# Probabilities of the new keys turned for two heads at once, and value sums closed by 32-row matmuls

### What does this kernel compute?

```python
q, k, v = (einsum(x, W).reshape(bsz, 32, heads, 128) for ...)   # 32 query heads, 8 key heads
q, k = rope(rmsnorm(q)), rope(rmsnorm(k))
k_all = concat([k_cache[block_table], k])      # 512 cached keys and 32 new ones
v_all = concat([v_cache[block_table], v])
scores = where(valid, einsum('bqhd,bkhd->bhqk', q, k_all) * SCALE, -1e30)
probs = softmax(scores)
o = einsum('bhqk,bkhd->bqhd', probs, v_all)
x = x + einsum('bse,de->bsd', o, Wo)
```

### Which lines change?

The probabilities of two steps now lie side by side in one row of the buffer, `[keys | new | new | keys]`, so that the 2 x 32 new keys are adjacent. There are four such slots where there were three. Every second step transposes the 64 new columns at once, and ScalarE copies the two halves of the result to the rows of their sequence, in an unpadded buffer. The value sum of a step is left open after its four blocks of cached keys (counted by `weighed`). A step later, or in the same even step, a matmul over only the 32 rows of the sequence closes it (`weigh_new`). As before, a float32 matmul is issued as two passes. The order on TensorE in an even step is: scores, four transposes, `weigh_new(i-2)`, `weigh(i-1)`, `weigh_new(i-1)`; in an odd step: scores, five transposes, `weigh(i-1)`. The copy of the turned cached keys follows the two small copies in an odd step.

```diff
-    sm = sb("sm", [P, 3, KEYS + S])
+    sm = sb("sm", [P, 2, 2 * (KEYS + S)])
+    keys_at = lambda i: (0, KEYS + 2 * S)[i % 2]
+    new_at = lambda i: KEYS + S * (i % 2)
...
-    ptn = sb("ptn", [P, 2, TB, P])
+    ptn = sb("ptn", [P, 2, P])
...
         def turn_probs(i):
             pe.wait_ge(scaled, i + 1)
-            if i:
-                pe.wait_ge(pt_ready, i)
-            else:
+            if i >= 2:
+                pe.wait_ge(pt_ready, i - 1)
+            if i == 0:
                 pe.wait_ge(v_ready, NU - NR)
             for c in range(KC):
-                pe.transpose(pT[i % 2][:, P * c:P * (c + 1)], sm[:, i % 3, P * c:P * (c + 1)], m.ident[:])
-            pe.transpose(pN, sm[:, i % 3, KEYS:], m.ident[:]).then_inc(p_turned, 1)
+                last = pe.transpose(pT[i % 2][:, P * c:P * (c + 1)], sm_keys(i)[:, P * c:P * (c + 1)], m.ident[:])
+            if i % 2:
+                if i >= 3:
+                    pe.wait_ge(ptn_ready, i // 2)
+                last = pe.transpose(pN, sm[:, i // 2 % 2, KEYS:KEYS + 2 * S], m.ident[:])
+            last.then_inc(p_turned, 1)
...
         def weigh(i):
...
             for c in range(KC):
-                pe.matmul(out, vg[:, b % 2, c, D * g:D * (g + 1)], pt[:, j, P * c:P * (c + 1)],
-                          start=(c == 0), stop=False)
-            pe.matmul(out, vn[:, b // TB, D * g:D * (g + 1)], ptn[:, j, b % TB], start=False,
+                last = pe.matmul(out_of(i), vg[:, b % 2, c, D * g:D * (g + 1)], pt[:, i % 2, P * c:P * (c + 1)],
+                                 start=(c == 0), stop=False)
+            last.then_inc(weighed, 1)
+
+        def weigh_new(i):
+            b, g = divmod(i, HK)
+            pe.wait_ge(ptn_ready, i // 2 + 1)
+            rows = slice(S * (b % TB), S * (b % TB + 1))
+            pe.matmul(out_of(i), vn[rows, b // TB, D * g:D * (g + 1)], ptn[rows, i % 2], start=False,
                       stop=True).then_inc(pv_done, 1)
...
             turn_probs(i)
-            if i:
+            if i % 2:
+                weigh(i - 1)
+            elif i:
+                weigh_new(i - 2)
                 weigh(i - 1)
+                weigh_new(i - 1)
...
+        weigh_new(STEPS - 2)
         weigh(STEPS - 1)
+        weigh_new(STEPS - 1)
...
         def leave_probs(i):
-            b, j = i // HK % TB, i % 2
+            rows = slice(S * (i // HK % TB), S * (i // HK % TB + 1))
             act.wait_ge(p_turned, i + 1)
+            if i % 2:
+                if i >= 3:
+                    act.wait_ge(pv_done, i - 1)
+                act.activation(ptn[rows, 0], pN[0:S], ACT.Copy)
+                act.activation(ptn[rows, 1], pN[S:2 * S], ACT.Copy).then_inc(ptn_ready, 1)
             if i >= 2:
-                act.wait_ge(pv_done, i - 1)
-            act.activation(pt[:, j], pT[j][:], ACT.Copy)
-            act.activation(ptn[S * b:S * (b + 1), j, b], pN, ACT.Copy).then_inc(pt_ready, 1)
+                act.wait_ge(weighed, i - 1)
+            act.activation(pt[:, i % 2], pT[i % 2][:], ACT.Copy).then_inc(pt_ready, 1)
```

More of the change, by code:

```diff
@@ L674, in phase_main @@
     fmax = sb("fmax", [P, 2, HK])
-    sm = sb("sm", [P, 3, KEYS + S])
+    sm = sb("sm", [P, 2, 2 * (KEYS + S)])
+    keys_at = lambda i: (0, KEYS + 2 * S)[i % 2]
+    new_at = lambda i: KEYS + S * (i % 2)
+    sm_of = lambda i: sm[:, i // 2 % 2, (KEYS + S) * (i % 2):(KEYS + S) * (i % 2 + 1)]
+    sm_keys = lambda i: sm[:, i // 2 % 2, keys_at(i):keys_at(i) + KEYS]
+    sm_new = lambda i: sm[:, i // 2 % 2, new_at(i):new_at(i) + S]
     mx = sb("mx", [P, 3])
@@ L688, in phase_main @@
     pK = bank[6][:, HK * S:HK * S + NH * P]
-    pF, pN = bank[6][:, 0:HK * S].rearrange("p (g s) -> p g s", s=S), bank[7][0:S, 0:P]
+    pF, pN = bank[6][:, 0:HK * S].rearrange("p (g s) -> p g s", s=S), bank[7][0:2 * S, 0:P]
     pJ = [bank[i][:].rearrange("p (g d) -> p g d", g=GH) for i in (2, 3, 4)]
@@ L703, in phase_main @@
         "new_turned", "new_out", "mask_ready", "scored", "maxed", "nm_ready", "probs_ready"))
+    ptn_ready, weighed = sem("ptn_ready"), sem("weighed")
     rden_ready, scaled, p_turned, pt_ready, pv_done, ot_ready = (sem(n) for n in (
@@ L781, in root @@
             pool.tensor_tensor(rstd[:, n % 2], ssq[:, n % 2], power[:], ALU.pow).then_inc(rstd_ready, 1)
-        pool.memset(ptn[:], 0.0).then_inc(cleared, 1)
         pool.memset(power[:], -0.5).then_inc(cleared, 1)
-        pool.wait_ge(cleared, 2)
+        pool.wait_ge(cleared, 1)
         for t in range(NT):
@@ L888, in turn_probs @@
             pe.wait_ge(scaled, i + 1)
-            if i:
-                pe.wait_ge(pt_ready, i)
-            else:
+            if i >= 2:
+                pe.wait_ge(pt_ready, i - 1)
+            if i == 0:
                 pe.wait_ge(v_ready, NU - NR)
             for c in range(KC):
-                pe.transpose(pT[i % 2][:, P * c:P * (c + 1)], sm[:, i % 3, P * c:P * (c + 1)], m.ident[:])
-            pe.transpose(pN, sm[:, i % 3, KEYS:], m.ident[:]).then_inc(p_turned, 1)
+                last = pe.transpose(pT[i % 2][:, P * c:P * (c + 1)], sm_keys(i)[:, P * c:P * (c + 1)], m.ident[:])
[4 more added lines that the diff above has]
+            last.then_inc(p_turned, 1)
+        out_of = lambda i: pO[i // GH % 2][:, P * (i % GH):P * (i % GH + 1)]
         def weigh(i):
             b, g = divmod(i, HK)
-            half, j = i // GH, i % 2
-            out = pO[half % 2][:, P * (g % GH):P * (g % GH + 1)]
             pe.wait_ge(pt_ready, i + 1)
[L902 to L905, removed]
+            if i % GH == 0 and i // GH >= 2:
+                pe.wait_ge(ot_ready, i // GH - 1)
             if g == 0:
@@ L1005, in exps @@
                 act.wait_ge(rden_ready, i - 3)
-            act.activation(sm[:, i % 3], sm[:, i % 3], ACT.Exp, bias=nm[:, i % 3:i % 3 + 1], scale=SCALE,
+            act.activation(sm_of(i), sm_of(i), ACT.Exp, bias=nm[:, i % 3:i % 3 + 1], scale=SCALE,
                            accum_out=den[:, i % 4:i % 4 + 1]).then_inc(probs_ready, 1)
         def leave_probs(i):
-            b, j = i // HK % TB, i % 2
+            rows = slice(S * (i // HK % TB), S * (i // HK % TB + 1))
             act.wait_ge(p_turned, i + 1)
+            if i % 2:
[3 more added lines that the diff above has]
+                act.activation(ptn[rows, 1], pN[S:2 * S], ACT.Copy).then_inc(ptn_ready, 1)
             if i >= 2:
-                act.wait_ge(pv_done, i - 1)
-            act.activation(pt[:, j], pT[j][:], ACT.Copy)
-            act.activation(ptn[S * b:S * (b + 1), j, b], pN, ACT.Copy).then_inc(pt_ready, 1)
-        act.wait_ge(cleared, 2)
+                act.wait_ge(weighed, i - 1)
+            act.activation(pt[:, i % 2], pT[i % 2][:], ACT.Copy).then_inc(pt_ready, 1)
+        act.wait_ge(cleared, 1)
         for r in range(NR + 2):
@@ L1082, in maxes @@
                 dve.wait_ge(p_turned, i - 2)
-            dve.tensor_tensor_reduce(out=sm[:, j, 0:KEYS], in0=pS[i % 2][:], in1=mask[:, b % 2], scale=1.0,
+            dve.tensor_tensor_reduce(out=sm_keys(i), in0=pS[i % 2][:], in1=mask[:, b % 2], scale=1.0,
                                      scalar=fmax[:, b % 2, g:g + 1], op0=ALU.add, op1=ALU.max,
                                      accum_out=mx[:, j:j + 1]).then_inc(maxed, 1)
-            dve.tensor_copy(sm[:, j, KEYS:], fr[:, b % 2, g])
+            dve.tensor_copy(sm_new(i), fr[:, b % 2, g])
             dve.wait_ge(maxed, i + 1)
@@ L1090, in scale @@
         def scale(i):
-            j, d = i % 3, i % 4
+            d = i % 4
             dve.wait_ge(probs_ready, i + 1)
@@ L1094, in scale @@
             dve.wait_ge(rden_ready, i + 1)
-            dve.tensor_scalar(sm[:, j], sm[:, j], rden[:, d:d + 1], None, ALU.mult).then_inc(scaled, 1)
+            dve.tensor_scalar(sm_of(i), sm_of(i), rden[:, d:d + 1], None, ALU.mult).then_inc(scaled, 1)
         def leave_out(half):
```

### What did one profiled run look like?

The page is one execution under the profiler, slowest core; times in us unless marked ns, Lnnn a source line. Parts: engine busy times, 40 slices in busy tenths (PEclk is TensorE's granted clock), DMA queues, the critical chain, the costliest instruction groups (busy, mean ns, idle before and its releaser), DMA issues.

```text
span 387.8 us, 6232 instructions; the slowest of 8 cores (382.4 to 387.8 us)
## 1 busy us (share of the span) xinstructions
PE 365.9 (94%) x2098; PEld 246.4 (64%) x2098; DVE 195.6 (50%) x581; ACT 185.1 (48%) x544; POOL 150.5 (39%) x270
## 2 busy tenths in 40 slices
PE   8737987999999999999999999999999999999995
PEld 3315744744445444587787777787777778777773
DVE  5833336444645541766676767776766762002001
ACT  5112003648787983465666566565756663000000
POOL 5681616436675443468263634527071000000000
PEclk9885898999999999999999999999999999999998
DMA  7768998948999707042607060322429595000000
GB/s 157 194 140 219 210 202 286 262 146 253 305 310 305 284 1 218 2 145 74 217 1 217 3 188 32 115 104 66 153 73 286 208 309 213 0 0 27 2 0 27
DMA packets 22809, 57.68 MB, mean 149 GB/s; under 512 B 3225, under 2 KB 12250, under 8 KB 20218
## 3 DMA queue, kind: packets, MB, share of 16 engines
q1 hardware_dynamic: 16714, 37.80, 34.3%
q0 software_dynamic: 5600, 19.43, 15.4%
q10 hardware_dynamic: 464, 0.06, 0.1%
HBM read 56.68 MB, written 0.61 MB: 148 GB/s over the span
## 4 chain that ended last, share of the span: by engine, by line
PE 58%; DVE 1%; issue 0%; ACT 0%
PE bank L909 15%; PE bank L923 14%; PE bank L885 14%; PE bank L894 7%; PE bank L911 4%; PE bank L895 2%; PE bank L865 1%; PE bank L931 1%; PE bank L873 0%; ACT sm_t L1006 0%; DVE sm_t L1083 0%; DVE x L1110 0%; DVE new_v L1063 0%; DVE sm_t L1095 0%; DVE rope L1071 0%
## 5 line engine op out<-in xcount | busy, mean ns | idle before, releaser
L839 PE MATMUL bank<-wqkv,keys 128*128 128x512 f32 x160 | 73.4, 602 | 1.5 <-DMA wqkv<-in_wqkv 1.5
L1006 ACT ACTIVATE sm_t<-sm_t,nm_t 128x544 f32<-128x544 f32 x64 | 47.9, 749 | 48.1 <-DVE nm_t L1088 47.1
L909 PE MATMUL bank<-pt_t,wqkv 128*128 128x128 f32 x512 | 67.7, 275 | 0.0
L885 PE MATMUL bank<-keys,q 128*128 128x512 f32 x128 | 66.2, 600 | 0.0
L772 POOL COPY keys<-wqkv 128x256 f32 x112 | 43.1, 434 | 57.7 <-issue 57.7
L909 PEld LDWEIGHTS bank<-pt_t,wqkv 128*128 128x128 f32 x512 | 62.2, 192 | 0.8
L1014 ACT ACTIVATE pt_t<-bank 128x512 f32<-128x512 f32 x64 | 37.7, 588 | 42.7 <-PE bank L895 41.9
L923 PE MATMUL bank<-wqkv,q 128*128 128x512 f32 x128 | 55.6, 595 | 0.0
L894 PEld LDWEIGHTS bank<-ident,sm_t 128*128 128x128 f32 x256 | 31.7, 141 | 34.2 <-issue 24.7
L839 PEld LDWEIGHTS bank<-wqkv,keys 128*128 128x128 f32 x160 | 29.3, 194 | 31.6 <-issue 29.8
L923 PEld LDWEIGHTS bank<-wqkv,q 128*128 128x128 f32 x128 | 39.3, 309 | 15.7 <-DVE q L1101 0.8
(11 more groups left out here) (158 smaller groups left out, 459.4 us busy)
## 6 DMA issues: line engine op xcount, KB each, us to landing
wqkv<-in_wqkv SPq DMA_DIRECT2D x12, 1024.0 KB, 14.9
wqkv<-in_k_pages SPq DMA_DIRECT2D x8, 1024.0 KB
wqkv<-in_wo SPq DMA_DIRECT2D x8, 1024.0 KB, 12.9
q<-kpad SPq DMA_DIRECT2D x4, 576.0 KB, 10.3
wqkv<-kpad SPq DMA_DIRECT2D x4, 576.0 KB, 11.9
wqkv<-in_wb_t SPq DMA_DIRECT2D x1, 1024.0 KB, 8.2
keys<-in_xr SPq DMA_DIRECT2D x1, 512.0 KB, 6.0
new_k<-in_x SPq DMA_DIRECT2D x1, 512.0 KB, 11.0
```

The source lines that it names most:

```text
L839: last = pe.matmul(pJ[u % len(pJ)].rearrange("p g d -> p (g d)"), x[:, c], weights[:, n % W_RING, c], start=(c == 0), stop=(c == LC - 1))
L885: pe.matmul(pS[i % 2][:], q_of(b, g), kg[b % K_RING][:, :, g], start=True, stop=True).then_inc(scored, 1)
L909: pe.matmul(out, vg[:, b % 2, c, D * g:D * (g + 1)], pt[:, j, P * c:P * (c + 1)], start=(c == 0), stop=False)
L1006: act.activation(sm[:, i % 3], sm[:, i % 3], ACT.Exp, bias=nm[:, i % 3:i % 3 + 1], scale=SCALE, accum_out=den[:, i % 4:i % 4 + 1]).then_in ...
```

### How fast was the old version?

| | us |
|---|---|
| median of 3 runs | 389.96 (387.51 to 390.77) |
| profiled execution, its own time | 389.85 |
| span of its slowest core (cores: 382.4 to 387.8) | 387.8 |
| TensorE busy | 365.9 (94%) |
| VectorE busy | 195.6 (50%) |
| ScalarE busy | 185.1 (48%) |
| GpSimd busy | 150.5 (39%) |

### What did the forecast say?

The prediction took TensorE to bound the attention steps, VectorE close behind. 64 closings x 0.23 us is 14.7, less 3.5 for 32 removed transposes, or 11 us more: 400.5 us, range 388 to 409.

### What happened to the run time?

Change in run time: +5.2%.

The changed kernel takes 410.17 us (median of 4 runs, 408.82 to 412.49) beside 390.37 us (387.51 to 391.85) for the kernel before: ratio 1.0523, 95% interval 1.0445 to 1.0601. The forecast was 400.5 us with a range of 388 to 409, so the direction was right and the loss, 19.8 us, about twice the 10.5 forecast. The granted clock doesn't explain it: in the profiled executions the cores' means are 0.967 to 0.977 before and 0.971 to 0.982 after.

What follows compares the result with a forecast made beforehand.

Steps and rivals of the forecast that it cites:

- TensorE sets the pace, and that the closings lie on its path: Attention steps: TensorE's operations start back to back, VectorE close behind; the closing matmuls' extra 11 us is all on the path.
- 32 rows need a switch like the one seen at the new keys' scores: Closing matmuls over 32 rows between full ones: pay the array's shape change seen at matmuls into 32 output rows.
- a matmul that reads fewer rows needs no switch: Rival at the closings: transposes' saving remains, 388.5 us, or 386.5 if the softmax loop follows fully; no own chance given.
- a trip costs 0.23 us: Each closing matmul: 0.10 us gap, 0.11 exposed load, own first load 0.11; estimated 0.2 to 0.3, summed as 0.23.
- all 64 closings stand alone: Attention steps: every closing matmul stands alone between full ones and pays the switch, 64 x 0.23 or 14.7 us.
- VectorE and ScalarE would take back most of the transposes' saving: Softmax loop in the steps: has hardly room to follow a faster TensorE, leaving about 1 us of 3.5 if nothing else happened.

### Why the loss was foreseen and its size was not

**Main cause.** The matmul that closes a value sum now runs over 32 rows, between matmuls over 128. TensorE leaves its 128-row shape for it and comes back, 64 times, at about 0.39 us each: twice a gap of some 0.08 us, and twice a weight load of 0.11 us that nothing hides. With closings over 128 rows in the changed kernel (its sums then take in terms of other sequences, so it serves for measuring alone) the time was 388.17 us, no different from before (ratio 1.0003); with 32-row closings alone put into the kernel before it was 409.65 us, as slow as the changed kernel's 410.17.

**That TensorE sets the pace, and that the closings lie on its path: right.** The attention steps grew from 163.5 to 181.7 us on every core, 18.2 of the 19.8 us that the kernel lost.

**That 32 rows need a switch like the one seen at the new keys' scores: right.** The forecast took it from the only matmuls of the steps that used a part of the array, those that take the scores of the new keys into 32 output rows. Its rival, that a matmul that reads fewer rows needs no switch (388.5 us), fell. The Trainium skill, "TensorEngine Tiling (Array Packing)", Key Properties, says that a change of the tiling mode, not just of the tile, drains TensorE. This trace agrees, and gives the price: 0.09 us of nothing on the way in and 0.08 us on the way out.

**That a trip costs 0.23 us: wrong, and this is the step that failed.** It costs 0.39: 0.09 us of nothing before the small matmul, 0.11 for its own first load, 0.08 of nothing behind it, 0.11 for the next full load. The forecast read a price at the new keys' scores. It counted the gap before them (0.10) and the exposed load of the full matmul behind (0.11), and named the small matmul's own first load (0.11). These three make 0.32, more than its own estimate of 0.2 to 0.3 us, and yet the sum took 0.23. With 0.32 the forecast would have been 64 x 0.32 - 3.5 = 17 us more, about 407 instead of 400.5.

The fourth piece, the gap on the way out, was missed. The row of the new keys' scores lumps 16 passes together, and they overlap: one after another at 0.11 us they would take 1.75 us, and the next full load starts 0.57 us after the first of them. So their price can't be read from that row. A narrow window in the same trace of the kernel before, core 1, would have shown the gap:

```profile
250.93 0.27 PE L865 MATMUL bank<-q,new_k 128*32 128x128 f32 x1
251.13 0.30 PEld L885 LDWEIGHTS bank<-keys,q 128*128 128x128 f32 x2 [0.20 <-issue]
```

The last pass starts at 250.93, its 128 columns should be in by 251.04, and the load starts 0.09 us later.

With the measured price, 0.386 us to one digit more, the sum for the steps is: 62 closings in them x 0.386 = 23.9, less 32 transposes x 0.11 = 3.5, less 7 x 0.2 = 1.4, or 19.0 us. The 7 are places where the new keys' scores follow a closing directly and share its switch; the forecast had all 64 closings stand alone. Measured: 18.2. Of the 0.8 between them, 0.3 lies at 7 places where a transpose of the new keys' scores follows the closing and is held up by 0.06 us instead of 0.10, 0.1 is the way back of the last closing, behind the stretch, and 0.4 are waits at the first steps that only the kernel before has.

**That it is the trip, not the matmul: shown by putting two closings into one trip.** With both 32-row matmuls of a pair adjacent the kernel took 396.68 us, the steps 171.5 instead of 181.7. That is 10.2 us less for 31 trips fewer, 0.33 each. It falls short of 0.39 mostly because the small matmuls no longer stand beside the new keys' scores, and no switch is shared there: 7 x 0.2 = 1.4 us, and with it a trip is 0.37.

**That VectorE and ScalarE would take back most of the transposes' saving: right, and in size.** The forecast let the softmax loop, VectorE's maxima and scaling and ScalarE's exponentials, leave about 1 us of the 3.5. With closings over 128 rows the steps gained 1.35. The forecast gave no working for its 1 us, so that the size came out so near is in part luck. In that kernel a sequence takes 21.04 us, where TensorE's own operations need 21.17 (the kernel before) - 4 x 0.11 = 20.73, and VectorE waits for nothing but ScalarE. In the two kernels with 32-row closings, where TensorE is slower than that loop, the same paired transposes save 3.7 us (185.4 against 181.7). So the saving is real on its engine, and the loop leaves about a third of it.

### What carries over to other kernels?

Cutting a matmul's contraction to 32 rows saved no TensorE time here, where its 128 moving columns stayed the same (a further one beside its like cost 0.22 us, as a full one does). Standing alone between full-array matmuls it added a trip: two gaps and two weight loads in the open, 0.39 us, more than the 0.22 us of the matmul itself. Running it over the full height, with zeros as padding as in the kernel before, was the cheaper way (388.17 us against 410.17); where partial matmuls are wanted, putting two next to each other took back 10.2 us of the steps. And where a price is read from a group of passes, open a narrow window at both of its ends, count all four pieces, and put their sum into the forecast.

### What did the runs show of the hardware that was not expected?

- A 32-row matmul inside its own stretch costs what a full one costs: with two of them adjacent, four passes take from 273.82 to the next load at 274.45, of which 0.22 us is the second pair.
- Writing 32 output rows in a transpose makes no trip: in the kernel before the transpose into 32 rows stands with no gap between full operations (it starts at 257.80 and the next at 257.91), while before the matmuls into 32 rows TensorE stands still for 0.10 us.
- The softmax loop of VectorE and ScalarE had a period close to TensorE's own: a sequence took 21.04 us where the loop held TensorE up (closings over 128 rows) and 21.17 in the kernel before. The 94% of TensorE and 50% of VectorE on the page don't show it. VectorE's waits do: in the steps of both kernels it never waits for TensorE. ScalarE's alone would have misled, since in the kernel before it waits 13.9 us for the transposes.
